# A mixture-of-experts gate and the attention behind it, joined into one stage

**Trace summary.** One profiled execution on the slowest core, in us unless ns is written; L12 is line 12 of the kernel. 1 busy time (PEld: TensorE's weight loads), 2 busy tenths in 40 slices (PEclk: granted clock), 3 DMA queues, 4 the chain that ended last, 5 costly groups with the idle time before them and its releaser, 6 DMA issues. The chain is left out here.

```text
span 1260.8 us, 27910 instructions
## 1 busy us (share of the span) xinstructions
PE 1104.0 (88%) x10294; PEld 874.8 (69%) x10295; DVE 951.3 (75%) x2361; ACT 859.4 (68%) x1636; POOL 468.4 (37%) x579
## 2 busy tenths in 40 slices
PE   6739999987887899999879999999999927888886
PEld 3427777777346577777668898888988725666664
DVE  5946777758768699999837777777777827999996
ACT  5626888854357588888727666676677616888885
POOL 3966667721002133333310011110111134777774
PEclk9868999987999799999979999999999968999999
DMA  4000000020000200000010000000000012122110
GB/s 113 1 8 2 2 2 2 2 54 1 1 1 2 59 2 2 2 2 2 2 32 1 1 1 1 1 1 1 2 2 1 1 62 80 60 72 73 66 50 18
DMA packets 32472, 24.80 MB, mean 20 GB/s; under 512 B 9930, under 2 KB 32022, under 8 KB 32342
## 3 DMA queue, kind: packets, MB, share of 16 engines
q1 hardware_dynamic: 31766, 23.03, 6.1%
q10 hardware_dynamic: 576, 0.00, 0.0%
HBM read 8.34 MB, written 2.10 MB: 8 GB/s over the span
## 5 line engine op out<-in xcount | busy, mean ns | idle before, releaser
L1607 POOL TENSOR_TENSOR xattn_rstd<-xattn_ve,pow_half 128x1 f32<-128x1 f32 x32 | 17.6, 551 | 329.7 <-DVE xattn_ve L1846 329.7
L1809 DVE TENSOR_REDUCE xattn_negmax<-psum 128x4 f32<-128x308 f32 x128 | 61.3, 479 | 92.9 <-PE psum L1682 92.9
L1750 ACT ACTIVATE xattn_uv<-psum 128x616 f32<-128x616 f32 x124 | 84.8, 684 | 41.4 <-PE psum L1659 41.4
L1755 ACT ACTIVATE xattn_sc<-xattn_sc 128x308 f32<-128x308 f32 x128 | 58.9, 460 | 64.2 <-DVE xattn_sc L1816 60.6
L918 POOL TENSOR_TENSOR xattn_sc<-xattn_sc,xattn_negmax 128x616 f32<-128x616 f32 x64 | 77.8, 1216 | 52.1 <-DVE xattn_negmax L1187 52.1
L1192 DVE TENSOR_REDUCE ffn_negmax<-psum 128x8 f32<-128x1024 f32 x64 | 78.0, 1220 | 25.2 <-PE psum L1000 23.5
L1659 PE MATMUL psum<-ctxT,xattn_at 96*128 96x154 f32 x512 | 89.6, 297 | 1.5 <-DVE xattn_bt L1862 1.4
L1133 ACT ACTIVATE attn_pT<-psum 128x1024 f32<-128x1024 f32 x64 | 65.3, 1020 | 34.2 <-PE psum L1018 34.2
L1682 PE MATMUL psum<-xattn_uv,xT 128*128 128x308 f32 x256 | 87.6, 423 | 0.9 <-DVE xattn_uv L1865 0.9
L1192 DVE TENSOR_REDUCE attn_negmax<-psum 128x8 f32<-128x1024 f32 x64 | 77.8, 1215 | 13.9 <-PE psum L1000 13.9
L1659 PE MATMUL psum<-ctxT,xattn_bt 96*128 96x154 f32 x512 | 87.9, 294 | 0.0
(11 more groups left out here) (321 smaller groups left out, 3222.6 us busy)
## 6 DMA issues: line engine op xcount, KB each, us to landing
ffn_selected<-experts SPq DMA_DIRECT2D x64, 192.0 KB, 2.1
x<-in_x_dram SPq DMA_DIRECT2D x8, 256.0 KB, 4.7
out_dram<-x SPq DMA_DIRECT2D x8, 256.0 KB, 2.3
front_cin<-in_ctx_dram SPq DMA_DIRECT2D x4, 231.0 KB
w_gate<-in_L_ffn_w_gate_dram SPq DMA_DIRECT2D x1, 512.0 KB, 4.3
w_up<-in_L_ffn_w_fc_dram SPq DMA_DIRECT2D x1, 512.0 KB, 6.9
w_down<-in_L_ffn_w_proj_dram SPq DMA_DIRECT2D x2, 256.0 KB, 6.1
xattn_wq<-in_L_xattn_Wq_dram SPq DMA_DIRECT2D x1, 512.0 KB, 4.1
```

The lines of the kernel that those rows point to most:

```text
L1607: nc.gpsimd.tensor_tensor(rstd[:, b % 2:b % 2 + 1], ve[:, b % 2:b % 2 + 1], core.pow_half[:, 0:1], ALU.pow).then_inc(rstd_done, 1)
L1750: nc.scalar.activation(uv[:, n % 2, :, :, 2 * nk * j:2 * nk * (j + 1)], core.psum[:, bank:bank + 2, 0:WIDE].rearrange("p u (b k) -> p u b ...
L1755: nc.scalar.activation(probabilities(u), probabilities(u), ACT.Exp, scale=scale).then_inc(p_ready, 1)
L1809: nc.vector.tensor_reduce(negmax[:, u % 2, :], scores(u), X_AXIS, ALU.max, negate=True).then_inc(max_step, 1)
```

**Starting point.**

- time, median of 3 runs: 1263.65 us (1263.62 to 1264.09)
- the profiled execution's own time: 1262.89 us
- its span: 1260.8 us
- TensorE (PE) busy: 1104.0 us, 88%
- VectorE (DVE) busy: 951.3 us, 75%
- ScalarE (ACT) busy: 859.4 us, 68%
- GpSimd (POOL) busy: 468.4 us, 37%

**Reference program.**

```python
def _L1_ffn_ref(hidden_states, Wq, bq, Wk, bk, Wv, bv, Wg1, bg1, Wg2, bg2, Wo, bo):
    B, T, C = hidden_states.shape              # 32, 128, 128
    H, D = 16, C // 16
    pooled = hidden_states.mean(axis=1)
    logits = jax.nn.relu(pooled @ Wg1 + bg1) @ Wg2 + bg2        # 4 experts
    vals, idx = jax.lax.top_k(logits, 2)
    sm = jax.nn.softmax(vals, axis=-1)
    weights = jnp.zeros_like(logits).at[jnp.arange(B)[:, None], idx].set(sm)
    def moe_proj(W, b):                        # W: 4 x 128 x 128
        Wc = jnp.einsum('be,ecd->bcd', weights, W)
        bc = weights @ b
        return jnp.einsum('btc,bcd->btd', hidden_states, Wc) + bc[:, None, :]
    q, k, v = (moe_proj(W, b).reshape(B, T, H, D) for W, b in ((Wq, bq), (Wk, bk), (Wv, bv)))
    attn = jax.nn.softmax(jnp.einsum('bthd,bshd->bhts', q, k) / np.sqrt(D), axis=-1)
    return jnp.einsum('bhts,bshd->bthd', attn, v).reshape(B, T, C) @ Wo + bo
...
    x = _layernorm(x + _L1_ffn_ref(x, ...), axis=-1)
```

**Modification.** The body of `build_gate` becomes a function `gate_parts`, which makes the same buffers and semaphores within the attention's stage and returns one piece of program for each of four engines. The instructions in the pieces are the same. Each engine of the attention's block runs its piece first; where the barrier stood there are now waits on single semaphores. SyncE starts with the load of `w_o`, and then waits for `step` 5, which counts the steps up to the indices. `acted` 4 is the shares, `acted` 5 the mixed biases.

```diff
+def gate_parts(core, st, gate, idx, mixed_bias, pooled, w1, b1, w2, b2, be):
...
+    def on_pool(pool):
+        nc.gpsimd.iota(iota4[:, :], pattern=[[1, E4]], base=0, channel_multiplier=0, allow_small_or_imprecise_dtypes=True).then_inc(consts, 1)
+
+    def on_tensor(pe):
+        nc.tensor.matmul(core.psum[0:HG, 0, 0:B], w1[:, :], pooled[:, :], start=True, stop=True).then_inc(mm, 1)
+        pe.wait_ge(acted, 1)
...
+    def on_scalar(act):
+        act.wait_ge(mm, 1)
+        nc.scalar.activation(hid[:, :], core.psum[0:HG, 0, 0:B], ACT.Relu, bias=b1[:, :], scale=1.0 / T).then_inc(acted, 1)
...
+    def on_vector(dve):
...
+        v.tensor_scalar(diff[:, :], top[:, 0:2], top[:, 0:1], None, ALU.subtract).then_inc(step, 1)
+        v.max_index(idx[:, :], top[:, :], lg[:, :]).then_inc(step, 1)
+        dve.wait_ge(step, 5)
...
+    return on_pool, on_tensor, on_scalar, on_vector, step, acted
...
@@ build_attention8 @@
+        if gating is not None:
+            gate_pool, gate_tensor, gate_scalar, gate_vector, gate_step, gate_acted = gate_parts(core, st, *gating)
...
                     sp.wait_ge(loaded, 16 * n_load)
                 prefetch(sp, later, arrived)
                 if mixed:
+                    sp.wait_ge(gate_step, 5)
                     for b in range(B):
...
                 if mixed:
+                    gate_pool(pool)
+                    pool.wait_ge(gate_acted, 4)
                     mix(0)
...
             def _(pe):
+                if gating is not None:
+                    gate_tensor(pe)
                 if n_load:
                     pe.wait_ge(loaded, 16 * n_load)
...
                 nc.scalar.activation(first[:, :], core.zeros[:, 0:1], ACT.Exp).then_inc(first_done, 1)
+                if gating is not None:
+                    gate_scalar(act)
+                    act.wait_ge(gate_acted, 5)
...
             def _(dve):
+                if gating is not None:
+                    gate_vector(dve)
                 if n_load:
...
@@ build @@
-            lambda: build_gate(core, gate, chosen_experts, mixed_bias, pooled, g_w1, g_b1, g_w2, g_b2, g_be),
             lambda: build_attention8(core, "ffn1", T, None, None, None, mixed=(gate, mixed_bias, experts, chosen_experts),
-                                     close_wo_load=inp['L1_ffn_Wo'][:, :], close_v_bias=mixed_bias[:, 2, :], last=True),
+                                     close_wo_load=inp['L1_ffn_Wo'][:, :], close_v_bias=mixed_bias[:, 2, :], last=True,
+                                     gating=(gate, chosen_experts, mixed_bias, pooled, g_w1, g_b1, g_w2, g_b2, g_be)),
```

More of the change, by code:

```diff
@@ L799, in _ @@
                     mark_second(b - 1)
+def gate_parts(core, st, gate, idx, mixed_bias, pooled, w1, b1, w2, b2, be):
+    nc = core.nc
+    E4, HG = 4, 128
+    hid = st.sb("hid", [HG, B])
+    lg = st.sb("lg", [B, 8])
+    top = st.sb("top", [B, 8])
+    idf = st.sb("idf", [B, 2])
+    diff = st.sb("diff", [B, 2])
+    ex = st.sb("ex", [B, 2])
+    sm = st.sb("sm", [B, 2])
+    total = st.sb("total", [B, 2])
+    iota4 = st.sb("iota4", [B, E4])
+    w_1 = st.sb("w_1", [B, E4])
+    w_2 = st.sb("w_2", [B, E4])
+    w = st.sb("w", [B, E4])
+    wT = st.sb("wT", [E4, B])
+    diag = st.sb("diag", [B, B, 2])
+    consts, step, mm, acted = (st.sem(n) for n in ("consts", "step", "mm", "acted"))
+    def on_pool(pool):
[3 more added lines that the diff above has]
+        pe.wait_ge(acted, 1)
+        nc.tensor.matmul(core.psum[0:B, 1, 0:E4], hid[:, :], w2[:, :], start=True, stop=False)
+        nc.tensor.matmul(core.psum[0:B, 1, 0:E4], core.ones[0:1, 0:B], b2[:, :], start=False, stop=True).then_inc(mm, 1)
+        pe.wait_ge(step, 11)
+        nc.tensor.transpose(core.psum[0:E4, 2, 0:B], w[:, :], core.ident[0:B, 0:B]).then_inc(mm, 1)
+        pe.wait_ge(step, 12)
+        nc.tensor.matmul(core.psum[:, 3, 0:B * 2], core.ones[0:B, :], diag[:, :, :].rearrange("p b e -> p (b e)"), start=True, stop=True).then_inc(mm, 1)
+        pe.wait_ge(step, 13)
+        for k in range(3):
+            nc.tensor.matmul(core.psum[:, 4 + k, 0:B], be[:, k, :], wT[:, :], start=True, stop=True).then_inc(mm, 1)
+    def on_scalar(act):
+        act.wait_ge(mm, 1)
+        nc.scalar.activation(hid[:, :], core.psum[0:HG, 0, 0:B], ACT.Relu, bias=b1[:, :], scale=1.0 / T).then_inc(acted, 1)
+        act.wait_ge(step, 4)
+        nc.scalar.activation(ex[:, :], diff[:, :], ACT.Exp).then_inc(acted, 1)
+    def on_vector(dve):
+        v = nc.vector
+        dve.wait_ge(consts, 1)
+        v.memset(lg[:, :], NEG).then_inc(step, 1)
+        dve.wait_ge(mm, 2)
+        dve.wait_ge(step, 1)
+        v.tensor_copy(lg[:, 0:E4], core.psum[0:B, 1, 0:E4]).then_inc(step, 1)
+        dve.wait_ge(step, 2)
+        v.max(top[:, :], lg[:, :]).then_inc(step, 1)
+        dve.wait_ge(step, 3)
+        v.tensor_scalar(diff[:, :], top[:, 0:2], top[:, 0:1], None, ALU.subtract).then_inc(step, 1)
+        v.max_index(idx[:, :], top[:, :], lg[:, :]).then_inc(step, 1)
+        dve.wait_ge(step, 5)
+        v.tensor_copy(idf[:, :], idx[:, 0:2]).then_inc(step, 1)
+        dve.wait_ge(acted, 2)
+        v.tensor_reduce(total[:, 0:1], ex[:, :], X_AXIS, ALU.add).then_inc(step, 1)
+        dve.wait_ge(step, 7)
+        v.reciprocal(total[:, 1:2], total[:, 0:1]).then_inc(step, 1)
+        dve.wait_ge(step, 8)
+        v.tensor_scalar(sm[:, :], ex[:, :], total[:, 1:2], None, ALU.mult).then_inc(step, 1)
+        dve.wait_ge(step, 9)
+        v.tensor_scalar(w_1[:, :], iota4[:, :], idf[:, 0:1], sm[:, 0:1], ALU.is_equal, ALU.mult).then_inc(step, 1)
+        v.tensor_scalar(w_2[:, :], iota4[:, :], idf[:, 1:2], sm[:, 1:2], ALU.is_equal, ALU.mult).then_inc(acted, 1)
+        dve.wait_ge(step, 10)
+        dve.wait_ge(acted, 3)
+        v.tensor_tensor(w[:, :], w_1[:, :], w_2[:, :], ALU.add).then_inc(step, 1)
+        dve.wait_ge(step, 11)
+        v.tensor_tensor(diag[:, :, :], core.ident[0:B, 0:B].rearrange("p (b a) -> p b a", a=1).broadcast_to([B, B, 2]),
+                        sm[:, :].rearrange("p (a e) -> p a e", a=1).broadcast_to([B, B, 2]), ALU.mult).then_inc(step, 1)
+        dve.wait_ge(mm, 3)
+        v.tensor_copy(wT[:, :], core.psum[0:E4, 2, 0:B]).then_inc(step, 1)
+        dve.wait_ge(mm, 4)
+        v.tensor_copy(gate[:, :], core.psum[:, 3, 0:B * 2]).then_inc(acted, 1)
+        dve.wait_ge(mm, 7)
+        v.tensor_copy(mixed_bias[:, :, :], core.psum[:, 4:7, 0:B]).then_inc(acted, 1)
+    return on_pool, on_tensor, on_scalar, on_vector, step, acted
@@ L802, in build_attention8 @@
 def build_attention8(core, name, nk, w_q, w_k, w_v, cross=False, b_q=None, b_k=None, transposed=None, causal=False,
                      clip=False, guard=False, mixed=None, recip_all=None, later=(), close_wo=None, close_wo_load=None,
-                     close_v_bias=None, last=False, residual_bias=None, value_mean=None):
+                     close_v_bias=None, last=False, residual_bias=None, value_mean=None, gating=None):
     nc, inp = core.nc, core.inp
@@ L865, in build_attention8 @@
             csum_done, mean_turned, mean_done = (st.sem(n) for n in ("csum_done", "mean_turned", "mean_done"))
+        gate_pool = gate_tensor = gate_scalar = gate_vector = gate_step = gate_acted = None
+        if gating is not None:
+            gate_pool, gate_tensor, gate_scalar, gate_vector, gate_step, gate_acted = gate_parts(core, st, *gating)
         n_load = len(weights)
@@ L1894, in _ @@
                 add_to_pool(B - 1)
[L1897 to L1979, removed]
```

**Effect.** Run time went down by 0.57%.

The changed kernel takes 1257.38 us (median of 4 runs, 1256.46 to 1257.78) against 1263.87 us before (median of 4, 1263.62 to 1266.63). The ratio is 0.9943, 95% interval 0.9925 to 0.996: faster by 6.5 us between the medians, half a per cent. The interval stands for a gain of 5.1 to 9.5 us. The profiled execution took 1257.78 us, with a span of 1255.9 us.

What follows compares the result with a forecast made beforehand. VectorE was taken to bound the last attention's steady state, unchanged; in the seam before it, one chain waits longest for the expert fetch. Fetch 6.0 us earlier: 1263.65 - 6.0 = 1257.6 us, range 1255.3 to 1260.3.

Steps and rivals of the forecast that it cites:

- The load of `w_o` in front of the fetch: Seam before the last attention: w_o and first index read took 2.67 us; issued at gate start, lets fetch go at 1021.1 to 1021.5.
- The barrier: Between gate and last attention: one of the things the fetch stands behind; the change takes it away, no size of its own given.
- The start of the fetch: Seam: w_o and the indices (1020.44 plus a read of about 0.7) both say about 1021.3 in place of 1027.35, 6.0 us earlier.
- Carried unchanged to the end: Last attention after the seam: later work follows the mix, and VectorE's rhythm carries the 6.0 us shift unchanged to the end.
- a risk from the clock at the seam: Seam: clock of 0.53 decides how fast first scores run; a shorter pause may shift it by a microsecond either way.
- The other side: Gate: earlier transfers or code loading slow its small steps, eating over half the gain; about 1262.5 us; chance of the same 0.06.

**Why the prediction was right.**

**The main cause: the first fetch of the experts leaves 6 us earlier, and most of that is the rest of the gate, which the fetch no longer waits for.** The kernel went from 1263.87 to 1257.38 us, ratio 0.9943 (0.9925 to 0.996); forecast were 1257.6 us and a gain of 6.0. The chain that decides the seam between the gate and the attention runs from the indices over the copy of the two chosen experts (the fetch) and their mix to the first scores. In the traces the fetch moved from 1027.35 to 1021.37 us and the first scores from 1040.15 to 1034.11, which is 6.04 us. With the fetch put back behind the whole gate, the gate and the attention still in one block and `w_o` still loaded early, the fetch stood 4.97 us behind the indices in place of 1.00: a loss of 3.97 us, two thirds of the gain. That kernel took 1262.78 us, ratio 0.9987 to the kernel before, which is 5.4 us above the changed one; the 1.4 us beyond the seam were not separated, but in its one profile the gate began 2.8 us later than in the changed kernel's, behind work that the edit doesn't touch. The other third is the load of `w_o` (1.77 us) and the barrier (0.17 us).

**The load of `w_o` in front of the fetch: right.** The forecast took 2.67 us from its issue to the first fetch, and saw it leave the chain as it moves to the start of the gate. In the changed kernel it is issued at 1018.41 and lands 1.7 us later, before the indices are there. With the gate and the attention in one block, and the load put behind the indices, the 2.67 us came back as they were, of which 1.0 is the read of the indices that is needed anyway; the first scores stood 1.72 us later behind the indices. The kernel took 1258.08 us, ratio 0.9966, only 0.7 above the changed one; in the profiles of the two, a gate that ended 0.22 us earlier and an end of the kernel that was 1.27 us shorter hide the rest. With the two stages kept and `w_o` loaded a stage earlier the fetch gained 1.77 us, and the kernel took 1262.16 us. The Trainium skill ("DMA: Bandwidth & Descriptors", section "Rules for kernel authors") advises to issue a DMA early, do compute, and wait on its semaphore late, so that the fixed setup cost overlaps; by that the trace agrees, with 1.7 us of landing that are now hidden under the gate.

**The barrier: small, and not priced.** The forecast named it among what lay between the indices and the fetch and gave it no share of its own. In the trace before it has only 0.27 us, from the end of the mixed biases (1024.41) to the issue of `w_o` (1024.68). Two kernels fetch behind the whole gate and load `w_o` early, one with two stages and one with a single block; they differ by the barrier and the start of a new block: 0.17 us at the fetch, 0.20 at the first scores. A barrier between stages is worth what it makes wait, and here nearly all of that is the fetch and the load; joining the stages was the means to issue them early.

**The start of the fetch: one piece too small, and the time right with some luck.** The forecast was 1021.3 us and came from two bounds, `w_o` at 1021.1 to 1021.5 and the indices at 1020.44 with a read of them of about 0.7. The fetch left at 1021.37. The first read took 1.00 us (1020.37 to 1021.37), not 0.7: the figure had been taken from the spacing of fetches in the running sequence (1.19 us less the issue of 0.5). The indices alone set the start, since `w_o` had landed at about 1020.1. By themselves and with the 0.7 they would have given 1021.1; the bound from `w_o`, which did not bind, lifted the forecast to 1021.3. The two errors nearly cancelled.

**Carried unchanged to the end: right for the stage, not for every drain.** VectorE was busy 38.14 of 40 us in the steady state, as before (38.13), and the lead went from 6.04 us at the first sequence to 6.13 at the 29th of 32. In the first profile of the changed kernel 1.3 us were lost over the last three sequences, with the granted clock at its lower level (0.50) for the last 10.8 us of the span. In a second profile of the same kernel the clock fell only 5.0 us before the end, and the last three sequences took 6.99 us, as in the kernel before (7.00). Over the six profiles of all the kernels that way took 6.99 to 7.13 us where the clock fell 4.3 to 5.8 us before the end, and 8.26 only where it fell 10.8 before. The forecast looked for a risk from the clock at the seam, where the first scores came 6.03 us earlier at VectorE and then kept that; the places where the clock varied were the end of the kernel and the stage before the gate. The measured 6.5 us between the medians is thus 6.0 us of lead within an interval of 5.1 to 9.5; that the median came within 0.3 us of the forecast is closer than these variations allow one to expect, and partly luck.

**The other side, a gate slowed by earlier transfers or by code loading in the middle of it: did not happen.** From the start of the gate's IOTA to the end of the mixed biases it took 5.63 us after (1018.71 to 1024.34) and 5.62 before, though the first fetches now run during the gate's last 3 us.

The Trainium skill ("TensorE: Matmul & The Clock Gate", Part 1) says that the clock has two states, 1.2 and 2.4 GHz, and that the number of matmuls which run at the lower one at the start of a kernel differs from run to run of the same kernel. The traces agree: the stretches in which the clock does not change show 0.50 or 1.00 of it, and at the end of the kernel, too, the fall came at another place, 10.8 and 5.0 us before the end in two executions of the same kernel.

**What to carry to other kernels.**

Where a stage starts with an idle pause, look for the transfer that ends it and write down everything that its issuing engine waits for: here two words of index were enough, and the fetch had waited for the rest of the gate (3.97 us), for a load that is first used some 48 us after its issue (1.77) and for a barrier (0.17). A prediction of such a change is a subtraction of timestamps along one chain, as long as the engine that bounds the following stage has no slack in which the lead could get lost. When a gain of half a per cent is judged, compare the seam in the traces from one event to the next, since what happened ahead of it and in the drain moved the whole time by one to three microseconds here.

**What the runs showed of the hardware that was not expected.**

- SyncE reads two indices before the first fetch, and the fetch is issued 1.00 us behind the write of the indices, the same in both profiles of the changed kernel, and 0.99 behind the mixed biases when it waited for those. Nearly all of that is the read and not the wait for the semaphore: where SyncE issued the load of `w_o` on the same semaphore, with no read, it left 0.03 us behind the indices (1020.15 to 1020.18). In the running sequence a fetch with its two reads takes 1.18 us (14.20 for 12).
- The clock fell to 0.50 for 3.4 us at 1014.1 in the kernel that fetches behind the gate, in a stage that its edit doesn't touch, and at nearly the same place in the kernel that keeps two stages and loads `w_o` early, but not in the other four profiles. The runs of the two spread over 3.8 and 3.7 us (1259.89 to 1263.72, 1260.25 to 1263.92). In both the gate started at 1021.2 in place of 1018.2 to 1018.9. Part of that is older than the fall of the clock: the same GpSimd step stands at 1005.04 and 1004.96 us, against 1003.85 in the kernel before, and one near the start of the kernel at 35.74 and 35.61, against 33.72 to 34.15 in the other four. With one profile of each, it isn't shown whether this changes with the execution or with the build, nor what makes the clock fall there.
